# The causal mask of the first attention scores: from products on TensorE to the operation of VectorE that takes the maxima

### What is the reference?

```python
x = L0_attn_x                                    # (32, 256, 128)
xn = _layernorm(x, axis=-1)
# attention
q, k, v = (xn @ W.T + b ...)                     # 16 heads of 8
scores = jnp.einsum('bhqd,bhkd->bhqk', q, k) / math.sqrt(hd)
scores = jnp.where(causal, scores, -jnp.inf)
attn = jax.nn.softmax(scores, axis=-1)
out = jnp.einsum('bhqk,bhkd->bhqd', attn, v) ... @ Wo.T + bo
# experts
gates = top_vals / jnp.sum(top_vals, ...)        # two of eight experts
y = jnp.einsum('eth,ehd->etd', silu(h1) * h3, w2)
out = jnp.einsum('etd,te->td', y, cw) + silu(xf @ sw1) * (xf @ sw3) @ sw2
x = x + attention(xn) + experts(xn)
```

### What was edited?

The two mask products of each beat go, and with them `ident_r`, the rounded copy of the mask and the semaphore `c_mask`. The last score product of a beat now ends the accumulation and tells VectorE. `later` becomes two blocks of 128 columns, zeros and the triangle. Instead of two reduces, each over both heads, VectorE runs four `tensor_tensor_reduce` a beat, one for each head and half of the queries: each adds the mask to the scores, takes the maximum into `accum_out`, and writes the masked scores to a new SBUF tile `masked`, which nothing reads. `max_done` counts four a beat instead of two.

```diff
-        ident, ident_r = sb("ident", [P, P]), sb("ident_r", [P, P], F32R)
-        later = sb("later", [P, P], F32R)
+        ident = sb("ident", [P, P])
+        later, masked = sb("later", [P, QT, P]), sb("masked", [P, 2, 2, (1 + QT) * P])
...
+        MAXIMA = 4
...
-            nc.gpsimd.memset(later0, 0.0).then_inc(c_small, 1)
+            nc.gpsimd.memset(later[:], 0.0).then_inc(c_small, 1)
...
-                nc.vector.reduce_max(own[:, QT * s, j0:j0 + 2], sc[:, :, 0:P], AX.X).then_inc(max_done, 1)
-                nc.vector.reduce_max(own[:, QT * s + 1, j0:j0 + 2], sc[:, :, 2 * P:4 * P], AX.X).then_inc(max_done, 1)
+                for i in range(2):
+                    nc.vector.tensor_tensor_reduce(
+                        out=masked[:, u % 2, i, 0:P], in0=sc[:, i, 0:P], in1=later[:, 1], scale=1.0, scalar=MASKED, op0=ALU.add,
+                        op1=ALU.max, accum_out=own[:, QT * s, j0 + i:j0 + i + 1]).then_inc(max_done, 1)
+                    nc.vector.tensor_tensor_reduce(
+                        out=masked[:, u % 2, i, P:(1 + QT) * P], in0=sc[:, i, S:2 * S], in1=later[:].rearrange("p c k -> p (c k)"), scale=1.0,
+                        scalar=MASKED, op0=ALU.add, op1=ALU.max,
+                        accum_out=own[:, QT * s + 1, j0 + i:j0 + i + 1]).then_inc(max_done, 1)
...
-            nc.vector.tensor_copy(ident_r[:], ident[:]).then_inc(c_mask, 1)
...
-            nc.vector.tensor_copy(later[:], later0).then_inc(c_mask, 1)
...
-                        pe.wait_ge(max_done, 2 * (BEATS * n + b))
+                        pe.wait_ge(max_done, MAXIMA * (BEATS * n + b))
...
+                if first:
+                    own.then_inc(qk_scores, 1)
...
-                                 kst[n % 2][head, g, s * S:(s + 1) * S], start=qt == 0, stop=False)
+                                 kst[n % 2][head, g, s * S:(s + 1) * S], start=qt == 0, stop=qt == 1)
...
-            def mask_scores(n, b):
-                for i in range(2):
-                    last = nc.tensor.matmul(sc_bank(n, b)[:, i].rearrange("p (c k) -> p c k", k=P)[:, 0:4:3], ident_r[:],
-                                            later[:].unsqueeze(1).broadcast_to([P, 2, P]), start=False, stop=True)
-                last.then_inc(qk_scores, 1)
...
-                    if own:
-                        mask_scores(n, b)
```

More of the change, by code:

```diff
@@ L168, in program @@
         order, before = ylflat[:, 6 * P:7 * P], ylflat[:, 7 * P:8 * P]
-        ones, later0, bv_rows = on[:, 0], on[:, 1], on[:, 2]
+        ones, bv_rows = on[:, 0], on[:, 2]
         xin = xin_own + [hidS[2][:, i].rearrange("p (t d) -> p t d", d=D) for i in range(2)]
@@ L212, in program @@
         c_stacks, c_va, c_mcol = sem("c_stacks"), [sem(f"c_va{i}") for i in range(2)], sem("c_mcol")
-        c_rank, c_nothing, c_mask = sem("c_rank"), sem("c_nothing"), sem("c_mask")
+        c_rank, c_nothing = sem("c_rank"), sem("c_nothing")
         wT_ready, wT_copied = sem("wT_ready"), sem("wT_copied")
@@ L550, in _ @@
             inverse_deviation(0)
-            nc.gpsimd.affine_select(out=later0, in_=later0, compare_op=ALU.is_ge, fill=MASKED, base=0,
+            nc.gpsimd.affine_select(out=later[:, 1], in_=later[:, 1], compare_op=ALU.is_ge, fill=MASKED, base=0,
                                     pattern=[[-1, P]], channel_multiplier=1).then_inc(c_const, 1)
@@ L982, in split_max @@
                 hi, lo, src = cols[:, 0], cols[:, 1], mx[:, c].rearrange("p t j i -> p t (j i)")
-                dve.wait_ge(max_done, 2 * (BEATS * n + BEATS // NC * (c + 1)))
+                dve.wait_ge(max_done, MAXIMA * (BEATS * n + BEATS // NC * (c + 1)))
                 if n > 0:
@@ L1240, in score_products @@
                     if a == 0 and b == 0:
-                        pe.wait_ge(max_done, 2 * BEATS)
+                        pe.wait_ge(max_done, MAXIMA * BEATS)
                     else:
@@ L1250, in score_products @@
                         pe.wait_ge(xT_copied, AHEAD + 1)
-                        pe.wait_ge(c_mask, 2)
                     elif n == 0 and b == 1:
@@ L1255, in score_products @@
                     elif n == 0:
-                        pe.wait_ge(max_done, 2 * (b - 1))
+                        pe.wait_ge(max_done, MAXIMA * (b - 1))
                     else:
-                        pe.wait_ge(max_done, 2 * (BEATS * n + b))
+                        pe.wait_ge(max_done, MAXIMA * (BEATS * n + b))
                 for half in range(2):
@@ L1264, in score_products @@
                         for i in range(2):
-                            by_query(n, b, g, s, of_pair(other_pair(b))[2], i, half)
+                            own = by_query(n, b, g, s, of_pair(other_pair(b))[2], i, half)
                 if second:
                     last.then_inc(kq_scores, 1)
+                if first:
+                    own.then_inc(qk_scores, 1)
             def by_query(n, b, g, s, j0, i, qt):
                 head = slice(ROWS * (j0 + i), ROWS * (j0 + i + 1))
-                nc.tensor.matmul(sc_bank(n, b)[:, i, qt * S:(qt + 1) * S],
+                return nc.tensor.matmul(sc_bank(n, b)[:, i, qt * S:(qt + 1) * S],
                                  qst[n % 2][head, g, s * S + qt * P:s * S + (qt + 1) * P],
-                                 kst[n % 2][head, g, s * S:(s + 1) * S], start=qt == 0, stop=False)
+                                 kst[n % 2][head, g, s * S:(s + 1) * S], start=qt == 0, stop=qt == 1)
             def by_key(a, g, s, j0, i, kt):
@@ L1358, in base @@
                 if f == LAST:
-                    pe.wait_ge(max_done, 2 * BEATS * GROUPS)
+                    pe.wait_ge(max_done, MAXIMA * BEATS * GROUPS)
                 for t in range(NT):
```

### Where does the old version spend its time?

One profiled execution on the slowest core, in us unless ns is written; L12 is line 12 of the kernel. 1 busy time (PEld: TensorE's weight loads), 2 busy tenths in 40 slices (PEclk: granted clock), 3 DMA queues, 4 the chain that ended last, 5 costly groups with the idle time before them and its releaser, 6 DMA issues.

```text
span 932.0 us, 22403 instructions
## 1 busy us (share of the span) xinstructions
PE 825.3 (89%) x7800; PEld 632.3 (68%) x7800; DVE 675.1 (72%) x1980; ACT 484.4 (52%) x842; POOL 512.6 (55%) x628
## 2 busy tenths in 40 slices
PE   4788889989899999989889999999989998999883
PEld 4657666767667676767667676767667676767562
DVE  6878767777787777867798786778776676766434
ACT  4423555555555554555555554555645555555550
POOL 3771746565574747556474755647465454444451
PEclk9996999999999999999999999999999999999996
DMA  7434240514333241523425151333415142331105
GB/s 206 131 90 97 65 108 31 131 36 102 87 79 80 66 125 59 132 72 93 117 60 125 47 143 54 93 105 79 118 48 130 37 111 62 92 83 47 59 26 147
DMA packets 103821, 83.30 MB, mean 89 GB/s; under 512 B 13919, under 2 KB 86757, under 8 KB 103712
## 3 DMA queue, kind: packets, MB, share of 16 engines
q1 hardware_dynamic: 94496, 64.92, 27.9%
q0 software_dynamic: 9216, 16.94, 5.7%
HBM read 31.30 MB, written 25.33 MB: 61 GB/s over the span
## 4 chain that ended last, share of the span: by engine, by line
PE 44%; DVE 32%; issue 10%; POOL 5%; ACT 5%; DMA 2%; SPq 0%; DVEq 0%; POOLq 0%; ACTq 0%
PE A L1278 6%; PE Bk L1424 6%; PE Sc L1285 5%; DVE mx L978 5%; DVE bhid L1014 4%; DVE bhid L1011 4%; PE Y L1315 3%; PE Bk L1408 3%; DVE mx L977 3%; PE M L1362 3%; PE M L1224 2%; PE Bk L1398 2%; PE Bk L1400 2%; ACT xghi L684 2%; PE Bk L1399 2%
## 5 line engine op out<-in xcount | busy, mean ns | idle before, releaser
L525 POOL TENSOR_SCALAR_AFFINE_SELECT pt<-pt 128x512 f32<-128x512 f32 x256 | 166.0, 649 | 312.3 <-ACT pt L665 311.9
L665 ACT ACTIVATE pt<-A 128x768 f32<-128x768 f32 x256 | 208.0, 812 | 91.2 <-PE A L1278 87.0
L509 POOL DMA_INDIRECT ychoice<-ysb,yidx x160 | 159.0, 994 | 40.0 <-issue 40.0
L977 DVE TENSOR_REDUCE mx<-Sc 128x2 f32<-128x256 f32 x248 | 104.2, 420 | 89.0 <-PE Sc L1285 88.5
L978 DVE TENSOR_REDUCE mx<-Sc 128x2 f32<-128x512 f32 x248 | 168.6, 680 | 0.0
L1278 PE MATMUL A<-qst,kst 32*128 32x256 f32 x1024 | 129.4, 329 | 19.9 <-DVE mx L978 14.8
L1278 PEld LDWEIGHTS A<-qst,kst 32*128 32x128 f32 x1024 | 78.4, 184 | 74.0 <-issue 58.7
L1285 PE MATMUL Sc<-later,ident_r 128*128 128x256 f32 x496 | 128.1, 341 | 0.0
L1271 PE MATMUL Sc<-kst,qst 32*128 32x256 f32 x992 | 127.5, 335 | 0.0
L499 POOL DMA_INDIRECT byexp<-xn,slot_u x112 | 110.9, 990 | 28.4 <-issue 26.6
L1285 PEld LDWEIGHTS Sc<-later,ident_r 128*128 128x128 f32 x496 | 76.0, 193 | 34.5 <-issue 2.5
(11 more groups left out here) (220 smaller groups left out, 1618.9 us busy)
## 6 DMA issues: line engine op xcount, KB each, us to landing
xgb<-byexp SPq DMA_DIRECT2D x160, 65.0 KB
qst<-qkhi SPq DMA_DIRECT2D x64, 128.0 KB
kst<-qkhi SPq DMA_DIRECT2D x64, 128.0 KB
yl<-ychoice SPq DMA_DIRECT2D x26, 256.0 KB, 3.4
qst<-qklo SPq DMA_DIRECT2D x32, 128.0 KB
kst<-qklo SPq DMA_DIRECT2D x32, 128.0 KB
res<-in_L_attn_x SPq DMA_DIRECT2D x16, 256.0 KB
out<-res SPq DMA_DIRECT2D x16, 256.0 KB, 2.4
```

What stands on the lines that cost most here:

```text
L509: nc.gpsimd.indirect_dma_start(out=ychoice[:], in_=ysb[k % 2][:, u, :], in_offset=None, out_offset=bass.IndirectOffsetOnAxis(ap=yidx[n % 2 ...
L525: nc.gpsimd.affine_select(out=diag, in_=diag, compare_op=ALU.is_ge, fill=0.0, base=0, pattern=[[0, 2], [0, 2], [1, P]], channel_multiplier ...
L665: nc.scalar.activation(pt[:, p % SLOTS], A[:, :, 0:3 * P], ACT.Exp, scale=SCALE).then_inc(exp_done, 1)
L977: nc.vector.reduce_max(own[:, QT * s, j0:j0 + 2], sc[:, :, 0:P], AX.X).then_inc(max_done, 1)
```

### What were the times without the change?

| | before |
|---|---|
| median of 3 runs | 930.97 us (930.8 to 935.01) |
| the profiled execution's own time | 933.96 us |
| its span | 932.0 us |
| mean granted clock of TensorE | 0.978 |
| TensorE busy with products | 825.3 us (89%), 7800 of them |
| TensorE busy with weight loads | 632.3 us (68%) |
| VectorE busy | 675.1 us (72%), 1980 instructions |
| ScalarE busy | 484.4 us (52%) |
| GpSimd busy | 512.6 us (55%) |
| chain of waits, by engine | TensorE 44%, VectorE 32%, issue 10%, GpSimd 5%, ScalarE 5%, DMA 2% |

### Did it help?

Run time went up by 1.8%.

| | before | after |
|---|---|---|
| median | 932.99 us (930.8 to 936.2, 4 runs) | 951.28 us (945.23 to 951.39, 4 runs) |
| ratio to before | | 1.018, 95% interval 1.0145 to 1.0216 |
| profiled execution, its span | 933.96 us, 932.0 us | 951.34 us, 949.5 us |
| mean granted clock of TensorE | 0.978 | 0.951 |
| TensorE busy, products | 825.3 us, 7800 | 781.9 us, 7288 |

The change makes the kernel 18 us slower.

A forecast was written before the change was run, and what follows sets the result against it. The prediction took VectorE to become the engine that paces the loop. On the chain of waits it set plus 58 us for VectorE against 35 us less for TensorE: about 23 us slower, 954 us, range 908 to 995.

The forecast's parts named there:

- plus 58 us from VectorE: Maxima on the chain of waits: 80 beats already there pay 48 us, those that join some 10.
- The time of the accumulator: Each VectorE maximum needs one more short instruction to come out, 0.1 to 0.15 us each, four times a beat.
- Two more operations: VectorE reads the same 768 elements a beat in four operations for two: 0.16 to 0.4 us more a beat.
- VectorE as the engine that paces the loop: 16 beats of 0.6 us raise VectorE from 42 to 52 of 55 us a group, before its waits.
- TensorE's saving: Two mask products fewer in each of 256 beats: about 25 us off the chain, perhaps 10 from shorter later waits.
- The way to a faster kernel: Accumulator without own instruction, VectorE operations overlap: 0.2 us more a beat, TensorE's saving prevails, about 905 us; faster by over 0.5%: 0.27.

### Why was the prediction right in its number and wrong in two of its terms?

The main cause: VectorE takes 0.17 us longer for the maxima of a beat, the step of the loop that handles two heads of one sequence (1.11 us from first start to next instead of 0.94), in each of 256 beats, and TensorE may not write the next first scores until they are done. That half of the change alone, with zero products left on TensorE in place of the mask, takes 951.8 and 952.7 us; the whole change takes 951.3 and 952.4; before is 933. TensorE's half alone, two reduces and no mask products, takes 934.6 us. So VectorE's half costs 17 to 20 us whether the products are there or not, and TensorE's half gives nothing in either case.

| VectorE's work in a beat | median from first start to next | time |
|---|---|---|
| two reduces | 0.94 us | 933 us |
| four reduces | 1.06 us | 940.5 us |
| four masking operations | 1.11 us | 951.3 to 952.7 us |
| four reduces and a small copy between them | 1.12 us | 952.9 us |

**The forecast of 954 us** (range 908 to 995) against 951.3 measured, slower as forecast. It was the sum of plus 58 us from VectorE and minus 35 from TensorE. Measured one at a time these are about plus 19 and zero. Both terms were too large by some 35 to 39 us, and that the errors cancelled is luck. The direction rested on VectorE costing more than TensorE saves, and that held.

**The time of the accumulator** was the first failed step. The prediction took 0.1 to 0.15 us for each of four accumulator reads and so came to 0.6 us more a beat. The reads are there, 83 ns each in the record, but each begins with the operation behind it: four masking operations with their reads take 1.11 us, four plain reduces 1.06 us, so the reads, the second operand and the write together add 0.05 us a beat, and the whole is 0.17 us. The 0.6 us was also at the low end of the prediction's own terms, which add up to 0.56 to 1.0 us. Two more operations it put at 0.16 to 0.4 us; with four plain reduces in place of two they measured 0.12 us. The share of VectorE's extra time that reaches the end came out alike, 58 of 154 us in the prediction and 19 of 44 measured, but it is no fixed share: 7 of the first 31 us reached the end and 12 of the next 13.

**VectorE as the engine that paces the loop** failed with it, as a matter of busy time. The prediction had VectorE busy 52 of the 55 us of a group of 16 beats, which is 208 of 220 us; it is busy 178 in the stretch from 260 to 480 us, against 169 before. It has idle time and still delays the end, since what TensorE waits for is the moment of a result. With VectorE's half alone TensorE's wait for the maxima went from 14.8 to 30.2 us. The length of that wait doesn't give the cost: with four plain reduces it is already 27.0 us, in a kernel of 940.5 us.

**TensorE's saving** was the second failed step: the prediction took 25 us off the chain of waits and 10 more for shorter waits. Taken away alone, the mask products changed the time by a factor of 0.9994 (0.9955 to 1.0033). The same amount added, two more products a beat, cost 23 us (957.3 beside 934.3 us). The chain of waits before is one path, and the waits speak for another through VectorE that ends almost as late, though no run shows that path directly: with TensorE's part shorter, its waits for VectorE's hidden values and attention rows rise from 18.4 to 28.8 and from 9.3 to 20.8 us, 22 us together. Part may go back through the clock: from 100 to 900 us TensorE's granted clock was 0.99 before, 0.97 without the products and 0.95 in the change, where products of 512 columns stand on the chain at 0.43 us instead of 0.23. For the products taken away alone that is some 16 us at most (0.02 of 800 us, an estimate). How the loss divides between waits and clock the runs don't show.

**The clock as the cause of the slowdown**, the first theory after the result, fell. The Trainium skill, "TensorE: Matmul & The Clock Gate", section "What's actually happening", says that the throttled state is the default and activity releases it. The traces agree: from 100 to 900 us the granted clock went from 0.99 to 0.95 with the change, and with useless transposes put in it was 0.99 again. By the same page's section "Terms", the penalty is about the throttled time times one minus the ratio: an estimate of 26 us from 93 us at half clock after against 41 before (both worked out from the mean clocks of the two profiles). The runs contradict it as the price of this change. With zero products in place of the mask the clock from 100 to 900 us is 0.99 as before, and the kernel still takes 951.8 and 952.7 us. With useless transposes beside the change it took 948.7 us, beside 952.4 us for the change on the same chip, and the two intervals overlap almost wholly; as the transposes are work too, that run alone would not decide it.

**The way to a faster kernel** that the prediction named as the strongest had VectorE's operations overlap, with 0.2 us more a beat and 16 us on the chain, and TensorE's full saving prevail: 905 us. Its half on VectorE came close (0.17 us a beat and 19 us), though the accumulator does come out by an instruction of its own. It failed on TensorE's saving. Its sum doesn't come out either: 0.23 us on all 256 beats is 59 us and would have given 888; 905 leaves 42 us for it.

**Left open:** the steps are uneven. The first 0.12 us a beat cost 7 us, the next 0.05 cost 12. A plain copy of 0.06 us brings the second step as the masking operations do (on one chip 952.9 us with the copy and 952.7 with the masking operations, beside 941.9 with four reduces and a memset that took VectorE no time), so it needs nothing of their kind. Over 256 beats 0.05 us is 13 us, so the second step is passed on almost whole and the first for less than a quarter. That fits a path through VectorE that had some slack at first and none later, but no run shows it.

### What carries over to other kernels?

Cost a small operation on VectorE by the distance between starts, not by its recorded duration, and find out whether anything stands behind it. The chain of waits is one path among several: here the 25 us that it gave for the mask products was about the price of adding as many (23 us), and taking them away brought nothing. So take the suspected term out alone, and once double it, before moving work to the engine on the other side. In a loop where two engines hand results to and fro, 0.05 us more on the one that is three quarters busy can cost more (12 us here) than 0.23 us less on the one that looks full brings (nothing here).

### What did the runs show of the hardware?

- The accumulator read behind a VectorE operation with `accum_out` is recorded at 83 ns and moved the next operation by 0.02 us at most: behind a masking operation over 128 and 256 elements the next one starts after 0.20 to 0.21 and 0.34 to 0.35 us with it, behind plain reduces of the same sizes after 0.20 to 0.21 and 0.33 us.
- A small operation can cost VectorE less than its record says, or nothing: a memset ahead of the first reduce, 0.06 us in the record, left a beat at 1.06 us; a copy between the second and third, 0.14 us in the record, cost 0.06 us. Whether the place or the kind of operation makes the difference isn't shown.
- TensorE's granted clock from 100 to 900 us went with the work given to it: 0.99 to 1.00 in the profiles with the mask products, zeros or transposes in their place, 0.95 to 0.97 in the three without. Its whole-span mean says less, as the first 100 us differed between executions of one program, 0.91 and 0.64, with medians of 951.8 and 952.7 us.
